# Expert loop, last-tile weight splits and all remainders on VectorE in a routed SwiGLU sweep

## The edit

The loop over tiles becomes a loop over experts. Each engine reads the expert's first tile and the next expert's first tile from one small table (`starts`), runs its tiles without any split, and runs its last tile with the splits between its own operations. The remainders all go to VectorE. GpSimd issues the xg gathers two tiles ahead, the first two before the loop, then in each tile the ss and xr gathers, the next xg gather, and the scatter, whose landing it waits for before it goes on to the next tile. The six splits of the first expert are done ahead of the first tile's other operations. Semaphores that a wait compares with the tile number are raised by one at the start. The tables of tile experts and switches, and the operations in the recurrence sweep that count them, go.

```diff
+        def experts(eng, tile):
+            def expert(e, split):
+                t0 = eng.value_load(starts[0:1, bass.ds(e, 1)], min_val=0, max_val=NS - 1)
+                t1 = eng.value_load(starts[0:1, bass.ds(e + 1, 1)], min_val=1, max_val=NS)
+                with eng.If(t1 > t0 + 1):
+                    tile(t0, e, False)
+                    with eng.If(t1 > t0 + 2):
+                        tile(t0 + 1, e, False)
+                        with eng.If(t1 > t0 + 3):
+                            with eng.Fori(2, NT) as r:
+                                with eng.If(t1 > t0 + r + 1):
+                                    tile(t0 + r, e, False)
+                tile(t1 - 1, e, split)
+
+            with eng.Fori(0, E - 1) as e:
+                expert(e, True)
+            expert(E - 1, False)
...
 # GpSimd, per tile, after
+            def tile(t, e, split):
+                pool.tensor_copy(at_this[:], gather_at[:, bass.ds(t, 1)]).then_inc(at_this_done, 1)
...
+                fetch(ss[:], ss_dram, at_this[:], ss_loaded)
+                fetch(xr[:], x_rows, at_this[:], xr_loaded)
+
+                pool.wait_ge(xg_loaded, (t + 2) * 16)
...
+                pool.wait_ge(turned_x, t + 2)
+                settle(pool, settled)
+                fetch(xg[:], xs_dram, at_next[:], xg_loaded)
 
                 pool.wait_ge(yo_done, t + 1)
...
+                pool.wait_ge(out_stored, (t + 1) * 16)
+                pool.sem_inc(yo_free, 1)
...
-                if switch:
-                    split_lo(pool, U0, e + 1)
-                    split_lo(pool, D0, e + 1)
...
 # ScalarE, per tile
                 silu(0)
-                first_split(t, U1)
                 hi(G0)
                 hi(U0)
                 silu(1)
                 h_hi(0)
-                first_split(t, D0, D1)
                 hi(G1)
+                x_hi(t + 1)
                 hi(U1)
                 h_hi(1)
-                x_hi(t + 1)
                 hi(D0)
...
 # VectorE, per tile
+                lo(G0)
                 h_mul(0)
-                if isinstance(t, int):
-                    lo(U1, 0)
-                nxt(G0)
+                lo(U0)
                 h_lo(0)
-                if isinstance(t, int):
-                    lo(D1, 0)
                 h_mul(1)
-                nxt(G1)
+                lo(G1)
+                x_lo(t + 1)
                 h_lo(1)
-                x_lo(t + 1)
-                nxt(U1)
+                lo(U1)
...
                 dve.tensor_tensor(zb[:], psY[:], ss[:, 0:D], ALU.add).then_inc(z_done, 1)
+                lo(D0)
                 dve.wait_ge(zs_done, t + 1)
...
                 dve.tensor_tensor(yo[:], yo[:], xr[:], ALU.add).then_inc(yo_done, 1)
-                nxt(D1)
+                lo(D1)
...
 # recurrence sweep
-                    if first:
-                        for e in range(n * (E + 1) // UPS, (n + 1) * (E + 1) // UPS):
-                            count_starts(e)
```

More of the change, by code:

```diff
@@ L30 @@
 EPS = 1e-5
-GROUP = 8
 class Shapes:
@@ L49, in __init__ @@
         self.NS = self.NT + self.E
-        self.GROUPS = -(-(self.NS - 1) // GROUP)
-        self.PLACES = 1 + self.GROUPS * GROUP
 class Kit:
@@ L713, in recurrence_sweep @@
 def recurrence_sweep(nc, z, xT, xT_dram, W1, b1s, W2, b2, i0, ss_dram, slot, token, tok_dram, first_tile,
-                     tile_expert, tile_switch):
+                     starts):
     KD, NB, D, B, NCH = z.KD, z.NB, z.D, z.B, z.NCH
@@ L751, in recurrence_sweep @@
         state = k.sb("state", [P, NB])
[L752 to L755, removed]
         i1, i2 = (k.sb(f"init{n}", [P, NB]) for n in range(2))
@@ L792, in recurrence_sweep @@
         b2_mm = k.sem("b2_mm")
-        places = k.sem("places")
+        starts_done = k.sem("starts_done")
         table_written = k.sem("table_written")
@@ L855, in _ @@
             pool.memset(one[:], 1.0).then_inc(prep, 1)
-            pool.iota(iota_t[:], [[1, L]], base=0, channel_multiplier=0,
-                      allow_small_or_imprecise_dtypes=True).then_inc(places, 1)
             def tail(U, kb):
@@ L998, in _ @@
             lo(0)
[L1000 to L1020, removed]
+            dve.tensor_copy(starts[:], first_tile[0:1, :]).then_inc(starts_done, 1)
             def body(u0, seq, first):
@@ L1080, in _ @@
             output(NCH - 1)
-            finish_places()
+            dve.wait_ge(starts_done, 1)
         @block.tensor
@@ L1134, in _, with routed_sweep @@
             outputs(B * UPS - 1, UPS - 1, NCH - 1)
-def routed_sweep(nc, z, x, rgw, ruw, rdw, xs_dram, ss_dram, tok_dram, tile_expert, tile_switch,
-                 ident, out):
-    KD, NI, D, E, NS, T = z.KD, z.NI, z.D, z.E, z.NS, z.T
+def routed_sweep(nc, z, x, rgw, ruw, rdw, xs_dram, ss_dram, tok_dram, starts, ident, out):
+    KD, NI, D, E, NS, NT, T = z.KD, z.NI, z.D, z.E, z.NS, z.NT, z.T
     HALF = z.I // 2
@@ L1149, in routed_sweep @@
     G0, U0, G1, U1, D0, D1 = range(PARTS)
-    BY_POOL = (U0, D0)
     x_rows = x.rearrange("b s d -> (b s) d")
@@ L1169, in routed_sweep @@
         clipped = k.sb("clipped", [P, NS])
-        gather_at = k.sb("gather_at", [P, z.PLACES + 1], I32)
-        scatter_at = k.sb("scatter_at", [P, z.PLACES], I32)
+        gather_at = k.sb("gather_at", [P, NS + NT + 2], I32)
+        scatter_at = k.sb("scatter_at", [P, NS + NT + 2], I32)
         at_next = k.sb("at_next", [P, 1], I32)
@@ L1183, in routed_sweep @@
         wlo_done = [k.sem(f"wlo_done{q}") for q in range(PARTS)]
-        used = [k.sem(f"used{q}") for q in range(PARTS)]
         settled = k.sem("settled")
@@ L1189, in routed_sweep @@
         table = k.sem("table")
-        at_done = k.sem("at_done")
-        at_out_done = k.sem("at_out_done")
         xg_loaded = k.sem("xg_loaded")
+        xr_loaded = k.sem("xr_loaded")
         ss_loaded = k.sem("ss_loaded")
-        xr_loaded = k.sem("xr_loaded")
         out_stored = k.sem("out_stored")
@@ L1198, in routed_sweep @@
         xlo = k.sem("txlo")
+        at_next_done = k.sem("at_next_done")
+        at_this_done = k.sem("at_this_done")
+        at_out_done = k.sem("at_out_done")
+        zs_done = k.sem("zs_done")
+        yo_done = k.sem("yo_done")
+        hhi = [k.sem(f"thhi{n}") for n in range(2)]
+        used = [k.sem(f"used{q}") for q in range(PARTS)]
         sg_done = [k.sem(f"tsg_done{n}") for n in range(2)]
@@ L1201, in routed_sweep @@
         turned_h = [k.sem(f"turned_h{n}") for n in range(2)]
-        hhi = [k.sem(f"thhi{n}") for n in range(2)]
         hlo = [k.sem(f"thlo{n}") for n in range(2)]
         z_done = k.sem("z_done")
-        zs_done = k.sem("zs_done")
         zm_done = k.sem("zm_done")
-        yo_done = k.sem("yo_done")
+        yo_free = k.sem("yo_free")
         block = ctx.enter_context(nc.Block())
[L1210 to L1230, removed]
+        def experts(eng, tile):
[14 more added lines that the diff above has]
+            expert(E - 1, False)
         def part(q, e):
@@ L1249, in _, with split_hi, split_lo @@
                     sp.dma_start(raw[q][:], part(q, e)).then_inc(raw_loaded[q], 16)
-        def split_hi(act, q, e, t):
+        def split_hi(act, q, e):
             act.wait_ge(raw_loaded[q], (e + 1) * 16)
-            if t is not None:
-                act.wait_ge(used[q], t + 1)
             act.activation(whi[q][:], raw[q][:], ACT.Copy).then_inc(whi_done[q], 1)
-        def split_lo(eng, q, e):
-            eng.wait_ge(whi_done[q], e + 1)
-            eng.tensor_tensor(wlo[q][:], raw[q][:], whi[q][:], ALU.subtract).then_inc(wlo_done[q], 1)
+        def split_lo(dve, q, e):
+            dve.wait_ge(whi_done[q], e + 1)
+            dve.tensor_tensor(wlo[q][:], raw[q][:], whi[q][:], ALU.subtract).then_inc(wlo_done[q], 1)
         @block.gpsimd
         def _(pool):
+            pool.sem_inc(yo_free, 1)
             def fetch(dst, src, at, done):
@@ L1265, in fetch @@
                                         in_offset=bass.IndirectOffsetOnAxis(ap=at, axis=0)).then_inc(done, 16)
-            def scatter(t):
+            pool.wait_ge(table, 4)
+            for t in range(2):
+                at_least(pool, xg_loaded, t * 16)
+                pool.tensor_copy(at_next[:], gather_at[:, t:t + 1]).then_inc(at_next_done, 1)
+                pool.wait_ge(at_next_done, t + 1)
+                at_least(pool, turned_x, t)
+                fetch(xg[:], xs_dram, at_next[:], xg_loaded)
+            def tile(t, e, split):
+                pool.tensor_copy(at_this[:], gather_at[:, bass.ds(t, 1)]).then_inc(at_this_done, 1)
+                pool.wait_ge(at_this_done, t + 1)
+                settle(pool, settled)
+                fetch(ss[:], ss_dram, at_this[:], ss_loaded)
+                fetch(xr[:], x_rows, at_this[:], xr_loaded)
+                pool.wait_ge(xg_loaded, (t + 2) * 16)
+                settle(pool, settled)
+                pool.tensor_copy(at_next[:], gather_at[:, bass.ds(t + 2, 1)]).then_inc(at_next_done, 1)
+                pool.wait_ge(at_next_done, t + 3)
```

(134 more changed lines are left out.)

## The computation

```
xn = layernorm(x)
s  = recurrence(xn @ W1 + b1) @ W2 + b2
shared = (silu(xn @ sgw) * (xn @ suw)) @ sdw
e  = argmax(xn @ gate_w);  score = sigmoid(max(xn @ gate_w))
xs = (xn * score), sorted by expert
routed = (silu(xs @ rgw[e]) * (xs @ ruw[e])) @ rdw[e]     # rgw, ruw: 32 x 512 x 1024; rdw: 32 x 1024 x 512
out = x + s * silu(shared + routed)
```

## The kernel as it stood

| | |
|---|---|
| time, median of 3 | 4409.26 us (4401.57 to 4411.47) |
| span of the profiled execution | 4402.1 us |
| PE, DVE, ACT, POOL busy | 92%, 59%, 41%, 33% |
| tiles between 3000 and 4350 us | 67 |
| DVE remainders there | 110, mean 3.84 us (all: 2.28 at least, 3.14 median, 6.68 at most) |
| POOL remainders there | 55, mean 4.65 us |
| ACT roundings of weights there | 164, mean 1.92 us |
| PE waiting there for DVE's th and thT | 71.3 us in 28 waits, 24.3 us in 23 |
| granted PE clock, 3000 to 4200 us | 0.97 to 0.99 |
| counting operations in the recurrence sweep (L1006) | 33, median 0.31 us |

### Its profile

The page is one execution under the profiler, slowest core; times in us unless marked ns, Lnnn a source line. Parts: engine busy times, 40 slices in busy tenths (PEclk is TensorE's granted clock), DMA queues, the critical chain, the costliest instruction groups (busy, mean ns, idle before and its releaser), DMA issues. The chain is left out here.

```text
span 4402.1 us, 56358 instructions
## 1 busy us (share of the span) xinstructions
PE 4061.1 (92%) x17851; PEld 3246.7 (74%) x17852; DVE 2581.3 (59%) x3328; ACT 1813.5 (41%) x2581; POOL 1453.2 (33%) x1245
## 2 busy tenths in 40 slices
PE   7999999999788999999999999699999999999997
PEld 6888888888666777777777777577777777777776
DVE  4323232322488888888888888555556565655564
ACT  3222222222255555555555555333334333433432
POOL 2010110101055222222222222444445455554553
PEclk9999999999899999999999999899999999999999
DMA  4121211211120100000110000545455455555552
GB/s 162 60 86 67 76 71 71 83 60 77 48 61 25 40 29 29 29 29 29 39 48 29 29 29 10 217 174 183 172 181 198 165 199 203 201 204 183 181 200 86
DMA packets 197719, 447.12 MB, mean 102 GB/s; under 512 B 19705, under 2 KB 36281, under 8 KB 193794
## 3 DMA queue, kind: packets, MB, share of 16 engines
q1 hardware_dynamic: 165170, 346.24, 22.0%
q0 software_dynamic: 32464, 99.94, 6.3%
HBM read 345.38 MB, written 104.68 MB: 102 GB/s over the span
## 5 line engine op out<-in xcount | busy, mean ns | idle before, releaser
L85 PE MATMUL gate<-xT,w_hi 128*128 128x512 f32 x1536 | 601.3, 391 | 8.2 <-DVE w_lo L95 8.2
L86 PE MATMUL gate<-xT,w_hi 128*128 128x512 f32 x1536 | 600.1, 391 | 0.0
L87 PE MATMUL gate<-xT,w_lo 128*128 128x512 f32 x1536 | 599.6, 390 | 0.0
L1259 DVE TENSOR_TENSOR wlo<-raw,whi 128x2048 fp32r<-128x2048 f32 x128 | 488.2, 3814 | 23.0 <-ACT whi L1255 23.0
L521 DVE TENSOR_TENSOR h_act<-h_act,psU 128x512 f32<-128x512 f32 x128 | 88.0, 687 | 688.6 <-PE psU L87 688.5
L1466 PE MATMUL tY<-whi,thT 128*128 128x512 f32 x1264 | 431.9, 412 | 31.3 <-DVE thT L1399 27.4
L1255 ACT ACTIVATE whi<-raw 128x2048 fp32r<-128x2048 f32 x192 | 367.5, 1915 | 42.4 <-PE tU L87 22.3
L1100 PE MATMUL rpsY<-w_hi,rhT 128*128 128x512 f32 x512 | 222.5, 434 | 134.8 <-ACT rhT L899 134.8
L85 PEld LDWEIGHTS gate<-xT,w_hi 128*128 128x128 f32 x1536 | 290.0, 189 | 71.3 <-issue 5.8
L86 PEld LDWEIGHTS gate<-xT,w_hi 128*128 128x128 f32 x1536 | 289.9, 189 | 61.7
L87 PEld LDWEIGHTS gate<-xT,w_lo 128*128 128x128 f32 x1536 | 289.8, 189 | 61.6
(11 more groups left out here) (205 smaller groups left out, 9727.7 us busy)
## 6 DMA issues: line engine op xcount, KB each, us to landing
raw<-in_L_ffn_routed_gate_w SPq DMA_DIRECT2D x64, 1024.0 KB, 5.4
raw<-in_L_ffn_routed_up_w SPq DMA_DIRECT2D x64, 1024.0 KB, 5.0
raw<-in_L_ffn_routed_down_w SPq DMA_DIRECT2D x64, 1024.0 KB
xT_dram<-xT SPq DMA_DIRECT2D x16, 2048.0 KB, 6.3
xT<-xT_dram SPq DMA_DIRECT2D x14, 2048.0 KB, 7.8
x_in<-in_L_attn_x SPq DMA_DIRECT2D x16, 1024.0 KB, 6.0
xs_dram<-x_in SPq DMA_DIRECT2D x16, 1024.0 KB, 4.4
ss_dram<-y_sb SPq DMA_DIRECT2D x64, 256.0 KB, 2.0
```

The source lines that it names most:

```text
L85: pe.matmul(out, w[0], x[0], start=start, stop=False)
L86: pe.matmul(out, w[0], x[1], start=False, stop=False)
L87: return pe.matmul(out, w[1], x[0], start=False, stop=stop)
L1259: eng.tensor_tensor(wlo[q][:], raw[q][:], whi[q][:], ALU.subtract).then_inc(wlo_done[q], 1)
```

## Timing with the edit

Faster: a run takes 2.6% less time than it did.

The changed kernel takes 4287.92 us (median of 4, 4283.24 to 4292.0) against 4406.34 us of the kernel before (median of 4): ratio 0.9735, 95% interval 0.972 to 0.975, so 118 us less. The forecast was 4264 us, 4235 to 4315 us.

What follows compares the result with a forecast made beforehand. TensorE was taken to set the routed sweep's pace. Gains of 143 us (4.6 us times 31 experts) and 5 us for counting operations, less about 3 us for the first tile, control flow nothing, gave 4264 us, range 4235 to 4315 us.

Steps and rivals of the forecast that it cites:

- Main cause: Routed sweep: six remainders on VectorE alone take 13.7 us, against 15.3 us for its four now, so TensorE's product comes nearly on time.
- The failed step: Scatter landing ahead of the next tile's gathers: slower, about 4440 us, if VectorE waits over 2 us every tile; slower 0.03.
- What remains at each split: Routed sweep, around each split: about 1 us of 5.6 us excess stays, so 4.6 us times 31 experts, 143 us, goes.
- The recurrence sweep: The 33 counting operations that leave this sweep were 10 us of VectorE; 5 us counted as gain.
- The first tile: Start of the routed sweep: the later first tile costs about 3 us.
- Control flow nothing: The changed kernel's control flow was forecast to cost nothing.

## Review

### Why the prediction was right, and where it was off

- **Main cause: VectorE's weight remainders no longer share their time with GpSimd's.** A remainder is the subtraction of a rounded weight part, 128 x 2048 elements, from the raw one. The forecast said that six of 2.29 us on VectorE are less work than four of 3.84 us beside two on GpSimd, and that TensorE then gets the product of the hidden half (SiLU of gate times up) in time. That is what happened. All 192 remainders now take 2.28 to 2.29 us. With only this move made in the kernel before, it took 4235.77 us instead of 4404.32 us; with the two remainders put back on GpSimd in the changed kernel, that took 4394.59 us instead of 4287.92 us. The move is worth 169 us by the first and 107 us by the second, where the whole change gave 118 us. With it alone TensorE's wait for the product fell from 78.4 us to 1.2 us, and the clock granted to it between 3000 and 4200 us rose from 0.98 to 1.00.
- **The work alone does not give the size.** Six times 2.29 against four times 3.84 is 1.6 us less for each split; the move alone gave 169 us in 31 splits, 5.4 us each. What counts is where the long remainders stood: two of them, 5.3 and 5.5 us in most splits, came ahead of the last tile's output sum (zb, routed part plus shared rows), on which the SiLU, the next tile's SiLU and then the hidden half's product follow. From a split's first remainder to that sum VectorE took 17.7 us before and 12.2 us with all remainders its own. That this difference, 5.5 us, is the gain of each expert is read from its size.
- The Trainium skill, SBUF — State Buffer, section "Who interferes with whom", states that a VectorE instruction with two SBUF inputs contends with a GpSimd instruction that reads SBUF. It calls the pair of ports that the two engines share an exclusive lock, and says that the order of issue decides which of them blocks. The traces agree: with the two remainders back on GpSimd, VectorE's, begun 1.55 us into GpSimd's 4.61 us, took 5.22 us and ended 2.16 us after it; in the other order GpSimd's took 6.00 us.
- **The failed step: the landing of the scatter.** In the changed kernel GpSimd waits for each output scatter to land before it issues the next tile's gathers. The forecast charged the routed sweep nothing for this, and kept it as the way to a slower kernel, if it made VectorE wait for the shared rows by over 2 us in every tile. VectorE waited 5.1 us on average, but only in the one tile after each split. There GpSimd went on 7.0 to 10.2 us after it had issued the scatter (4.4 and 4.6 us in two of 31), and 3.1 to 3.2 us after it in other tiles; over all scatters the landing took 2.8 us in the median and 8.2 us at most. In experts of three tiles that is absorbed. In experts of two it reaches the last tile, since ScalarE's order has the late SiLU first and the first weight remainder now stands ahead of the hidden half's product, and TensorE waits 2.5 us on average (38.1 us in 15 waits between 3000 and 4250 us). With that wait moved from GpSimd to VectorE, which needs the buffer, the kernel took 4243.76 us, 44 us less, and experts of two tiles fell from 37.8 to 41.8 us to 36.2 us. That the landing is late since the next weights, 1 MB each, are loading at the same time is only an inference. At one such scatter (issued at 3562.55 us) the DMA share was 1.03 in the 4.5 us before and 0.55 in the 7.5 us after it, against 0.20 and 0.21 in the 3 us after the scatters one tile earlier and one later; it was not tested.
- **What remains at each split.** Before, an expert took about 5.6 us more than its two or three tiles at 17.87 us each, the time of a tile with no split near it. About 1 us of this was to stay. Without the landing wait 0.4 to 0.5 us stay (36.2 us against 35.7 for two tiles, 54.0 against 53.6 for three). The term was about twice what was measured; the gain of the routed sweep would then have been 150.5 us (1597.9 to 1447.4), against 140 forecast. With the landing wait it was 100.8 us. In the old loop, with only the remainders moved, it was 168.9 us (1429.0), so the new loop and order cost 18.4 us even without the wait.
- **The recurrence sweep.** I counted 5 us for the 33 operations that counted where experts start and that the change removes. The routed sweep began 11.7 us earlier. Between the scans at 1206.09 and 1429.68 us before (1202.88 and 1421.06 after), where all but the first two of those operations stood, 5.4 us went. The other 6 us, about 3 ahead of that stretch and the rest behind it, have no cause that I can show.
- **The first tile.** All six splits ahead of its other operations were put at 3 us. TensorE waited 8.0 us there for the hidden half's product, where before it waited 8.9 us for other things (3.8 and 2.9 us for GpSimd's remainders, 2.2 us for the input), so the net cost against the kernel before is small. Against the old loop with all remainders on VectorE it is not: the second tile's output sum came 57.8 us after the first remainder without the landing wait, and 47.7 us after it there.
- **Control flow nothing.** No run isolates it. TensorE's unexplained idle time before a tile's first matmul went from 18.1 us to 1.1 us, but it was 31.7 us in 31 waits under the same new loop with two remainders back on GpSimd, so it follows the remainders and not the loop. And the new loop has ScalarE load its table 62 times instead of once, 1.28 us each, which nobody forecast. One of them stands in the late chain of a two-tile expert, between the late SiLU of the sum and the next tile's. Alone, with the landing wait gone, they are within the 0.4 to 0.5 us per expert above; they were not taken away separately.

So the time fell into the range partly by luck, by two misses of opposite sign: 44 us lost to a wait that was named but left out of the sum, and some 17 us more than forecast from the sweep without it and from the stage ahead of it.

### What to carry to other kernels

If VectorE and GpSimd both run elementwise operations with two SBUF inputs, look at the minimum of VectorE's duration beside its mean: here 2.28 against 3.84 us said that four beside two on GpSimd cost VectorE more than all six alone (15.4 against 13.7 us). When one engine issues both gathers and stores, let the engine that needs the buffer wait for the store to land, not the one that issues: the wait in front of the gathers cost 44 us, and the new loop and order gave nothing back for it. And try the parts of a change alone: one part of this one was 52 us faster than the whole.

### What the hardware showed beyond that

- GpSimd's small operations and gathers are delayed by a VectorE remainder as well. A copy of one column of indices took 0.18 to 0.20 us, and 2.0 to 2.2 us beside a remainder; issuing the gather of the shared rows took 0.99 us, and 2.61 us beside one (2.6 to 2.8 us in the 31 tiles of the changed kernel where it began during a remainder):

```profile
3583.76 2.61 POOL L1228 DMA_INDIRECT shared_and_s<-ss_dram,at_this  x1 [0.83 <-POOL at_this L1240]
3586.67 0.95 POOL L1228 DMA_INDIRECT xr<-in_L_attn_x,at_this  x1 [0.30 <-issue]
3587.63 2.18 POOL L1248 COPY at_next<-gather_at 128x1 int32 x1
```

  (GpSimd's timeline of the changed kernel, in a last tile; a VectorE remainder runs from 3583.22 and another from 3587.48.)
- A loop written by expert, with several copies of the tile's code under conditions, ran 62 table loads of ScalarE in the routed sweep where the loop over tiles ran one. Why was not examined. In both the only functions in the sweep are Copy and SiLU.
